# W_O split inside the heads of a transformer layer, and three output tiles computed between the last value tiles

## The chip, the cores and the metric

One NeuronCore of a Trainium2 chip runs the kernel. The metric is device time in microseconds of one launch; 3 runs of the kernel before took 1919.45, 1920.08 and 1920.7 us, median 1920.08.

## The reference

One post-norm transformer layer in float32 on x of 2048 tokens by 512 (d_model), 16 heads of 128, feed-forward width 2048:

```
q, k, v = x @ W_Q[h] + b_Q, x @ W_K[h] + b_K, x @ W_V[h] + b_V        # per head h
scores  = q @ k.T / sqrt(128), causal mask
z       = softmax(scores) @ v
x1      = layernorm(x + sum_h z[h] @ W_O[h] + b_O)
w_q     = sign(w) * (|w| >= 0.7 * mean|w|)                            # w1 and w2 made ternary
out     = layernorm(x1 + gelu(x1 @ w1_q.T + b1) @ w2_q.T + b2)
```

## The kernel before

Nearly all products are made of three passes: each float32 operand is split into a high part (rounded by the copy to fp32r) and a low part (value minus high part), and high*high, high*low and low*high are added in PSUM. The high part is a ScalarE copy, the low part a subtraction on VectorE or GpSimd. Three stages follow one another on all engines.

**Attention** (attention_stage). A head has 12 projection units (q, k, v for four groups of 512 tokens), 40 score tiles of 128 keys by up to 512 queries (TILES_IN; group g has 4(g+1) tiles, the last four of a group narrower), and 40 value tiles (kind pv, L877 to L879). A score tile goes: copy out of PSUM (ScalarE) and running maximum (VectorE), subtraction of the maximum (sub, L737), exponential (L629), high part (hi, L558), sum over keys (sum, VectorE), low part (lo, GpSimd, L542), value matmuls. The order on every engine is a list written by position: head_items gives each item a position in units of one score tile, 40 to a head; value tile i stands 25 positions behind its score tile, and what runs past position 40 falls into the next head's frame. Each engine walks the frame's list in order, with waits on semaphores. The last frame (last_frame) holds only what the last head left over: score tiles 31 to 39 and value tiles 6 to 39, with the last head's normalisation. There SP's queue also sends out the reciprocals of the sums and reads them back spread over the partitions (kind spread, L441 and L446), GpSimd multiplies z by them (norm, L549), and SP stores z to a DRAM scratch (L451).

**Work of the next stage inside the last frame.** W_O is loaded from its input in 8 parts of two heads (wo_load, L1018) into two buffers, each split by ScalarE (L1022) and VectorE (L1028) at positions 3.0 + 2.9n (wo_split). The z of output tile 0 is loaded (zt_load, L1010) and split at position 10.5 (L1033, L1037), and its 16 heads' matmuls ("fill", L1182 to L1184) stand at positions 12.5 + 1.3h, between the value tiles.

**Output projection** (projection_stage). 16 output tiles of 128 tokens; tiles 0 to 3 are group 0, and so on. A tile is 16 heads of three matmuls into one of two PSUM banks (tile_heads). The z of tile i+1 is loaded into the single buffer zt_raw once tile i's low part was made, split into one of two pairs of buffers (zt_hi_part, zt_lo_part) at the start of tile i's round. VectorE's round (vector, L1149 to L1118) adds x + b_O, makes the layernorm's statistics, one sixteenth of the ternary weights (L1154, L1161), and x1, which POOL's queue stores. SP loads z of tile 1 right behind the last head's store. A hardware loop runs over pairs of tiles.

**Feed-forward** (ffn_stage): four groups of 512 tokens; transposes, 16 pairs of products with gelu between, layernorm. Its first transposes stand ahead of output tile 15.

Of the kernel before, what the change touches and what calls it, by code (L numbers as in the profile page):

```python
# [17 lines left out]
F32 = mybir.dt.float32  # L18
# [6 lines left out]
P = 128  # L25
# [87 lines left out]
def head_items():  # L113
# [68 lines left out]
def last_frame(heads, parts):  # L182

    extra = [(0.2, ("wo_load", 0)), (0.3, ("wo_load", 1)), (0.4, ("zt_load",))]
    per = heads // parts
    for n in range(parts):
        extra.append((3.0 + 2.9 * n, ("wo_split", n)))
        if n + 2 < parts:
            extra.append((3.3 + 2.9 * n, ("wo_load", n + 2)))
    extra.append((10.5, ("zt_split",)))  # L190
    extra += [(12.5 + 1.3 * h, ("fill", h)) for h in range(heads)]
    return frame(False, True, extra)
# [70 lines left out]
def attention_stage(nc, sem, sbuf, banks, ident, H, T, DM, DH, xT, wq, wk, wv, bqkv, f1, f2, abs_sums, z_dram, rinv_dram):  # L263
# [6 lines left out]
    WO_PARTS = 8  # L270
# [12 lines left out]
    x_raw = sbuf.over("x_raw", [P, GROUPS, C, BANK], F32, "odd")  # L283
    f_raw = sb("odd", "f_raw", [P, DM])
# [6 lines left out]
    z_raw = sb("q", "z_raw", [P, 2, BANK])  # L291
    vt = sb("q", "vt", [P, BANK])
# [60 lines left out]
    f_summed = sem("f_summed")  # L353

# [11 lines left out]
    bank_ring = [n % SBANKS for n in pair_tiles]  # L366

# [29 lines left out]
    def for_heads(eng, run):  # L397
# [8 lines left out]
        run(Head(None, H), last_frame(H, WO_PARTS))  # L406
# [5 lines left out]
    def sync(sp, wo_load, zt_load):  # L412
# [22 lines left out]
        def run(frame_head, items):  # L435
            for d, it in items:
# [28 lines left out]
                elif kind == "f_load":  # L465
# [18 lines left out]
    def gpsimd(pool):  # L484
# [167 lines left out]
    def vector(dve, wo_lo_part, zt_lo_part):  # L652
# [19 lines left out]
        def run(frame_head, items):  # L672
            for d, it in items:
# [109 lines left out]
    def tensor(pe, fill):  # L783
# [6 lines left out]
        def run(frame_head, items):  # L790
            for d, it in items:
# [88 lines left out]
                elif kind == "tsum":  # L880
# [4 lines left out]
                    last.then_inc(tsum_full, 1)  # L885
                elif kind == "fill":
                    if n == 0:
# [3 lines left out]
                    fill(pe, n)  # L891
# [6 lines left out]
        z_stored=z_stored, f_summed=f_summed, stores=16 * GROUPS * H // 2)  # L898
# [20 lines left out]
def projection_stage(nc, sem, sbuf, banks, before, H, T, DM, F, x, wo, bo, w1T, w2T, abs_sums, w1_t, w2_t, z_dram,  # L919
                     x1_dram):  # L920
# [643 lines left out]
```

## Time and profile before

| what | value |
|---|---|
| median of 3 runs | 1920.08 us |
| profiled execution | 1919.84 us |
| its span, first to last instruction | 1918.2 us |
| mean granted TensorE clock | 0.990 |
| PE busy | 1864.3 us (97%) |
| DVE (VectorE) busy | 1574.3 us (82%) |
| ACT (ScalarE) busy | 1208.1 us (63%) |
| POOL (GpSimd) busy | 982.4 us (51%) |

PE is TensorE, SP the engine that issues most DMAs. A matmul's duration in a row includes its pipeline; consecutive ones start 0.23 us apart at full clock for 512 columns, so starts tell the pace. A wait in brackets behind an instruction is the idle time before it and what ended it.

### The profile page before, as it was taken

To read this page: it belongs to the slowest core of one execution; us is meant where nothing else is said; L and a number is where in the kernel's file an instruction comes from. 1 tells how busy PE (TensorE), PEld (TensorE's weight loads), DVE (VectorE), ACT (ScalarE), POOL (GpSimd) and SP (SyncE) were. 2 spreads that over 40 slices of the span, in tenths; PEclk is the share of its full clock that TensorE was granted. 3 is DMA by queue.
4 is the path that set the end of the run, shared out by engine and by line. 5 is a ranking of instruction groups with operands and counts; after the bars stand their busy time and mean duration, and the time that the engine had idled before them with its cause. 6 is when DMAs were issued, how large, how long until landed. Compare 5 with 4: busy or idle time off the path is not lost.

```text
span 1918.2 us, 33378 instructions
## 1 busy us (share of the span) xinstructions
PE 1864.3 (97%) x9132; PEld 1535.2 (80%) x9132; DVE 1574.3 (82%) x2834; ACT 1208.1 (63%) x2386; POOL 982.4 (51%) x905
## 2 busy tenths in 40 slices
PE   9999999999999999999999999999986799999998
PEld 7888888888888888888888888878864588888886
DVE  5989989999999898989989999899898566645554
ACT  5777777777777777777777777777776112222221
POOL 1657566666666665656656666666656222211110
PEclk9999999999999999999999999999999899999999
DMA  4102111211111120202111111021132555401100
GB/s 132 40 23 51 28 45 36 49 34 45 29 50 29 45 49 26 50 23 51 34 41 39 50 30 51 24 50 29 28 99 61 183 201 187 142 28 44 44 22 23
DMA packets 103063, 107.58 MB, mean 56 GB/s; under 512 B 16624, under 2 KB 73968, under 8 KB 100848
## 3 DMA queue, kind: packets, MB, share of 16 engines
q1 hardware_dynamic: 100944, 101.11, 18.7%
q0 software_dynamic: 1280, 4.20, 0.6%
q8 instruction: 78, 1.28, 0.3%
q14 instruction: 89, 0.73, 0.1%
q10 hardware_dynamic: 672, 0.26, 0.1%
HBM read 80.25 MB, written 25.30 MB: 55 GB/s over the span
## 4 chain that ended last, share of the span: by engine, by line
PE 91%; DVE 4%; issue 2%; DMA 2%; ACT 1%; SPq 0%; POOL 0%; DVEq 0%; ACTq 0%; POOLq 0%
PE bank L811 9%; PE bank L813 9%; PE bank L812 9%; PE bank L877 7%; PE bank L843 6%; PE bank L844 6%; PE bank L842 6%; PE bank L879 6%; PE bank L878 6%; PE bank L1442 3%; PE bank L1443 3%; PE bank L1182 3%; PE bank L1184 3%; PE bank L1183 3%; PE bank L1426 3%; PE bank L1427 3%
## 5 line engine op out<-in xcount | busy, mean ns | idle before, releaser
L542 POOL TENSOR_TENSOR lo_odd<-p_odd,p_hi 128x512 fp32r<-128x512 f32 (+1 forms) x352 | 394.7, 1133 | 296.7 <-DVE bank L745 115.7
L542 POOL TENSOR_TENSOR lo_even<-p_even,p_hi 128x512 fp32r<-128x512 f32 (+3 forms) x288 | 326.9, 1146 | 226.7 <-ACT p_hi L558 91.1
L811 PE MATMUL bank<-x_hi,w_hi 128*128 128x512 f32 x768 | 320.0, 417 | 1.4 <-DVE w_lo L662 1.3
L715 DVE TENSOR_TENSOR top<-bank,top 128x512 f32<-128x512 f32 (+2 forms) x528 | 309.2, 586 | 8.5 <-ACT p_odd L558 5.2
L813 PE MATMUL bank<-x_hi,w_lo 128*128 128x512 f32 x768 | 301.8, 393 | 0.0
L812 PE MATMUL bank<-x_lo,w_hi 128*128 128x512 f32 x768 | 300.8, 392 | 0.0
L877 PE MATMUL bank<-p_hi,v_hi 128*128 128x512 f32 (+3 forms) x640 | 249.9, 391 | 7.1 <-POOL lo_odd L542 2.9
L842 PE MATMUL bank<-q_hi,k_hi 128*128 128x512 f32 (+3 forms) x640 | 232.6, 363 | 1.2 <-DVE top L715 1.1
L879 PE MATMUL bank<-p_hi,v_lo 128*128 128x512 f32 (+3 forms) x640 | 233.8, 365 | 0.0
L843 PE MATMUL bank<-q_lo,k_hi 128*128 128x512 f32 (+3 forms) x640 | 233.0, 364 | 0.0
L844 PE MATMUL bank<-q_hi,k_lo 128*128 128x512 f32 (+3 forms) x640 | 232.8, 364 | 0.0
L737 DVE TENSOR_TENSOR p_odd<-p_odd,bank 128x512 f32<-128x512 f32 (+1 forms) x352 | 210.2, 597 | 23.6 <-PE bank L862 22.5
L629 ACT ACTIVATE p_odd<-p_odd 128x512 f32<-128x512 f32 (+1 forms) x352 | 198.6, 564 | 28.0 <-DVE p_odd L737 27.6
L558 ACT ACTIVATE p_hi<-p_odd 128x512 fp32r<-128x512 f32 (+1 forms) x352 | 199.1, 566 | 4.0 <-PE bank L879 2.4
L558 ACT ACTIVATE p_odd<-bank 128x512 f32<-128x512 f32 (+1 forms) x352 | 185.4, 527 | 24.7 <-PE bank L844 14.1
L737 DVE TENSOR_TENSOR p_even<-p_even,bank 128x512 f32<-128x512 f32 (+3 forms) x288 | 173.2, 601 | 17.8 <-PE bank L862 16.8
L629 ACT ACTIVATE p_even<-p_even 128x512 f32<-128x512 f32 (+3 forms) x288 | 163.7, 568 | 30.1 <-DVE p_even L737 29.9
L751 DVE TENSOR_TENSOR bank<-bank,p_odd 128x512 f32<-128x512 f32 (+1 forms) x280 | 165.3, 590 | 9.4 <-ACT p_odd L629 9.2
L813 PEld LDWEIGHTS bank<-x_hi,w_lo 128*128 128x128 f32 x768 | 144.1, 188 | 32.5
L558 ACT ACTIVATE p_even<-bank 128x512 f32<-128x512 f32 (+3 forms) x288 | 153.1, 532 | 25.7 <-PE bank L844 15.7
L558 ACT ACTIVATE p_hi<-p_even 128x512 fp32r<-128x512 f32 (+3 forms) x288 | 164.0, 570 | 2.7 <-PE bank L879 1.4
L811 PEld LDWEIGHTS bank<-x_hi,w_hi 128*128 128x128 f32 x768 | 145.8, 190 | 22.6 <-DVE w_lo L662 1.7
(124 smaller groups left out, 3990.4 us busy)
## 6 DMA issues: line engine op xcount, KB each, us to landing
rinv_all<-rinv_scratch SPq DMA_DIRECT2D x64, 256.0 KB, 4.0
z_scratch<-z_raw SPq DMA_DIRECT2D x64, 256.0 KB, 2.4
zt_raw<-z_scratch SPq DMA_DIRECT2D x16, 1024.0 KB, 4.8
w_raw<-in_wk SPq DMA_DIRECT2D x16, 256.0 KB, 3.1
w_raw<-in_wv SPq DMA_DIRECT2D x16, 256.0 KB, 3.5
f_raw<-in_w SPq DMA_DIRECT2D x16, 256.0 KB, 4.3
f_raw<-in_w2T SPq DMA_DIRECT2D x16, 256.0 KB, 2.6
wo_raw<-in_wo SPq DMA_DIRECT2D x8, 512.0 KB, 3.3
```

The source lines that it names most:

```text
L542: pool.tensor_tensor(slot(s, n, True)[:, 0:w], slot(s, n)[:, 0:w], p_hi[:, n % PRING, 0:w].bitcast(F32), ALU.subtract).then_inc(lo_done, 1)
L558: return nc.scalar.activation(out, src, ACT.Copy)
L629: nc.scalar.activation(s[:, 0:w], s[:, 0:w], ACT.Exp, scale=SCALE).then_inc(exp_done, 1)
L737: dve.tensor_tensor(s[:, 0:w], s[:, 0:w], shift[:, columns(n)], ALU.subtract).then_inc(sub_done, 1)
L811: nc.tensor.matmul(out[:], w_hi[:, col, c, :], x_hi[:, c, blk], start=(c == 0), stop=False)
L812: nc.tensor.matmul(out[:], w_hi[:, col, c, :], x_lo[:, c, blk], start=False, stop=False)
L813: last = nc.tensor.matmul(out[:], w_lo[:, col, c, :], x_hi[:, c, blk], start=False, stop=(c == C - 1))
L842: nc.tensor.matmul(out[:, 0:w], k_hi[:, keys], q_hi[:, g % 2, qs], start=True, stop=False)
L843: nc.tensor.matmul(out[:, 0:w], k_hi[:, keys], q_lo[:, g % 2, qs], start=False, stop=False)
L844: last = nc.tensor.matmul(out[:, 0:w], k_lo[:, keys], q_hi[:, g % 2, qs], start=False, stop=(kt < 4 * g))
L877: nc.tensor.matmul(z_ps[:, cols], v_hi[:, keys], hi, start=(kt == 0), stop=False)
L879: nc.tensor.matmul(z_ps[:, cols], v_lo[:, keys], hi, start=False, stop=end).then_inc(pv_done, 1)
```

## The change

- W_O is split once per head inside the frames of heads 1 to 15: load of 256 KB into f_raw, ScalarE makes wo_high (in the place of vt), GpSimd wo_low, SP stores both to a DRAM scratch wo_dram. Head 0 is split in the last frame on ScalarE and GpSimd. In the last frame the split W_O is loaded straight into place by 8 DMAs issued by ScalarE, 1.8 positions apart (7.75 MB instead of 4).
- Output tiles 0, 1 and 2 are computed inside the last frame. Their z is split in four pieces of four heads each; the low parts by GpSimd for tile 0, alternately VectorE and GpSimd for tiles 1 and 2. Heads are taken in the order 1 to 15, then 0. Of tile 2, heads at positions from 33.8 on stand behind the last value tile.
- z of tiles 3 and 4 is loaded in the last frame once tile 0 is finished, tile 3 split at its end; later z tiles are loaded two ahead into two buffers. Output tiles use four PSUM banks instead of two. The thresholds' sum moves into the last frame. The projection's loops are written out. In the feed-forward stage banks and the place of xt_hi and xt_lo change.

```diff
+    for n, (pos, kind) in enumerate(((2.2, "wo_load"), (6.0, "wo_hi"), (6.9, "wo_lo"), (8.6, "wo_store"))):
+        put(pos, kind)
...
+TAIL_TILES = 3
+PIECES = 4
+WO_LOADS = 8
+
+PIECE_LO = (("pool", "pool", "pool", "pool"), ("dve", "pool", "dve", "pool"), ("dve", "pool", "dve", "pool"))
+TAIL = dict(wo=0.05, wo_step=1.8, wo0=3.5, zt=(0.5, 11.0, 17.5), hi=(4.4, 12.9, 22.0), hstep=1.2, lo=0.05,
+            fill=(4.1, 15.0, 25.0), step=1.1, thr=22.0, zt3=20.5, split3=33.5)
...
+def last_frame(heads):
+
+    extra = [(TAIL["wo"] + TAIL["wo_step"] * n, ("wo_get", n)) for n in range(WO_LOADS)]
+    extra += [(0.2, ("wo_raw0",)), (TAIL["wo0"], ("wo_first",)), (0.4, ("bo_load",))]
+    for i in range(TAIL_TILES):
+        extra.append((TAIL["zt"][i], ("zt_load", i)))
+        for n in range(PIECES):
+            extra += [(TAIL["hi"][i] + TAIL["hstep"] * n, ("zp_hi", i, n)),
+                      (TAIL["hi"][i] + TAIL["hstep"] * n + TAIL["lo"], ("zp_lo", i, n))]
+        extra += [(TAIL["fill"][i] + TAIL["step"] * n, ("fill", i, h)) for n, h in enumerate(fill_heads(heads))]
+    extra += [(TAIL["zt3"], ("zt_load", TAIL_TILES)), (TAIL["zt3"] + 0.1, ("zt_load", TAIL_TILES + 1)),
+              (TAIL["split3"], ("zt_split", TAIL_TILES))]
+    extra += [(TAIL["thr"], ("thr",)), (13.0, ("ft_load", 0)), (22.0, ("x_load", 0)), (22.5, ("x_load", 1))]
     return frame(False, True, extra)
...
                 elif kind == "wo_load":
+                    if frame_head.reg is None and frame_head.add == 0:
+                        continue
+
+                    head.wait(sp, f_summed, 2, 0)
+                    sp.dma_start(f_raw[:], wo[head.index(), :, :]).then_inc(wo_in, 16)
+                elif kind == "wo_store":
...
+                    head.wait(sp, wo_low_ready, 1, 0)
+                    h = head.index()
+                    sp.dma_start(wo_dram[h, 0, :, :], wo_high[:].bitcast(F32)).then_inc(wo_stored, 16)
+                    sp.dma_start(wo_dram[h, 1, :, :], wo_low[:].bitcast(F32)).then_inc(wo_stored, 16)
...
+                elif kind == "wo_lo":
...
+                    head.wait(pool, wo_high_ready, 1, 0)
+                    pool.tensor_tensor(wo_low[:], f_raw[:], wo_high[:].bitcast(F32), ALU.subtract
+                                       ).then_inc(wo_low_ready, 1)
...
+                elif kind == "wo_hi":
...
+                    head.wait(act, vx_full, GROUPS, 0)
+                    head.wait(act, wo_in, 16, 0)
+                    hi_part(wo_high[:], f_raw[:]).then_inc(wo_high_ready, 1)
...
+    SPLIT_IN = {i: {4: 1, 5: 2}.get(i, i - 2) for i in range(TAIL_TILES + 1, TILES)}
+    SPLIT_IN[TAIL_TILES] = 0
...
+    def wo_get(act, n):
+
+        hs = slice(max(1, n * 2), n * 2 + 2)
+        act.dma_start(wo_t[:, hs, :, :].bitcast(F32), wo_dram[hs, :, :, :].rearrange("h s e d -> e h s d")
+                      ).then_inc(wo_loaded[n], 16)
...
+    def zt_load(sp, i):
+        to = place(i)[0] if i < TAIL_TILES else later_raw(i)
+        if TAIL_TILES <= i < TAIL_TILES + 2:
+
+
+            sp.wait_ge(out_full, 1)
+        elif i >= TAIL_TILES + 2:
+
+            sp.wait_ge(z_lo_ready, i - 1 - TAIL_TILES)
...
+    def zt_hi_part(act, i):
+        act.wait_ge(z_loaded[i % 4], i // 4 * 16 + 16)
+
+        act.wait_ge(out_full, i - 1)
+        nc.scalar.activation(zt_hi[i % 2][:], later_raw(i)[:], ACT.Copy).then_inc(z_hi_ready, 1)
...
         dve.wait_ge(before["pv_done"], before["all_tiles"])
+        for s in before["z_stored"]:
+            dve.wait_ge(s, before["stores"])
+
+        for i in range(TILES):
+            if i == TILES - 1:
+                before_last()
+            for tile in range(TAIL_TILES + 1, TILES):
+                if SPLIT_IN[tile] == i:
+                    zt_lo_part(dve, tile)
...
+        for i in range(TAIL_TILES, TILES):
+            if i == TILES - 1:
+                before_last()
+
+            pe.wait_ge(z_lo_ready, i - TAIL_TILES + 1)
+            if i >= 4:
+
+                pe.wait_ge(r_ready, i - 3)
+            for h in range(H):
+                head_product(pe, i, h, h == 0, h == H - 1)
```

## Rows read from the trace of the kernel before

**Rows 1.** Page, the span in 40 slices: TensorE busy and its granted clock.
```profile
PE   9999999999999999999999999999986799999998
PEclk9999999999999999999999999999999899999999
```
**Rows 2.** Busy time by stretch: us, engines busy (instructions), clock, DMA share, GB/s.
```profile
640.00:728.10 88.10, 88.10 (x447) 72.77 (x446) 81.27 (x148) 66.97 (x138) 55.88 (x52) 1.00 0.16 40
...
1418.80:1480.90 62.10, 44.74 (x189) 33.17 (x187) 58.17 (x89) 44.70 (x79) 42.37 (x33) 0.92 0.29 97
1480.90:1500.60 19.70, 0.35 (x2) 0.30 (x2) 2.52 (x4) 3.79 (x3) 2.79 (x2) 0.61 0.46 134
1500.60:1506.00 5.40, 5.36 (x14) 4.22 (x14) 4.71 (x14) 0.78 (x2) 0.00 (x0) 0.54 0.75 252
1506.00:1657.00 151.00, 150.90 (x672) 124.89 (x671) 99.08 (x174) 28.29 (x27) 43.42 (x28) 1.00 0.55 194
```
**Rows 3.** TensorE's waits, 1390 to 1600: us in total, times, longest.
```profile
PE bank L1182 <- DVE zt_lo L1037: 21.4, 2, 19.0
```
**Rows 4.** The chain that ended last, 1470 to 1510: start, us, what.
```profile
1486.10 1.53 POOL z_raw L549
1487.64 0.39 SPq L451
...
1488.62 7.64 DMA zt_raw<-z_scratch
1496.35 1.92 ACT zt_hi L1033
1498.29 2.30 DVE zt_lo L1037
```
**Rows 5.** TensorE in order of time, output tile 1's 1st and 13th matmul.
```profile
1500.64 0.80 PE L1182 MATMUL bank<-wo_hi,zt_hi 128*128 128x512 f32 x1 [18.96 <-DVE zt_lo L1037]
...
1505.77 0.39 PE L1182 MATMUL bank<-wo_hi,zt_hi 128*128 128x512 f32 x1
```
**Rows 6.** VectorE in order of time, two consecutive rounds of the output projection.
```profile
1644.72 0.69 DVE L1149 TENSOR_TENSOR r_t<-bank,xb_t 128x512 f32<-128x512 f32 x1 [2.65 <-PE bank L1184]
...
1649.79 0.55 DVE L1118 TENSOR_SCALAR x_t<-r_t,mv,small 128x512 f32<-128x512 f32 x1
...
1655.60 0.69 DVE L1149 TENSOR_TENSOR r_t<-bank,xb_t 128x512 f32<-128x512 f32 x1 [2.56 <-PE bank L1184]
```
**Rows 7.** Last frame: groups (us, mean ns, idle before, releasers), then order of time.
```profile
L1028 DVE TENSOR_TENSOR wo_lo<-wo_raw,wo_hi 128x1024 fp32r<-128x1024 f32 x8 | 13.4, 1670 | 0.0
L1037 DVE TENSOR_TENSOR zt_lo<-zt_raw,zt_hi 128x2048 fp32r<-128x2048 f32 x1 | 3.3, 3283 | 0.0
...
L542 POOL TENSOR_TENSOR lo_odd<-p_odd,p_hi 128x512 fp32r<-128x512 f32 (+3 forms) x19 | 23.1, 1241 | 7.1 <-DVE bank L745 4.2 <-ACT p_hi L558 1.6 <-DVE bank L751 1.2
L542 POOL TENSOR_TENSOR lo_even<-p_even,p_hi 128x512 fp32r<-128x512 f32 (+3 forms) x12 | 16.4, 1376 | 11.7 <-DVE bank L751 7.3 <-DVE bank L745 3.1 <-ACT p_hi L558 1.2
...
1429.34 2.03 DVE L1028 TENSOR_TENSOR wo_lo<-wo_raw,wo_hi 128x1024 fp32r<-128x1024 f32 x1
...
1430.24 2.27 POOL L542 TENSOR_TENSOR lo_even<-p_even,p_hi 128x512 fp32r<-128x512 f32 x1
```
**Rows 8.** DMA issues, 1414 to 1426: count, KB each, us to landing.
```profile
zt_raw<-z_scratch SPq DMA_DIRECT2D x1, 1024.0 KB, 6.7
```
**Rows 9.** A steady head, instructions in order of time, from three engines.
```profile
710.90 0.60 ACT L558 ACTIVATE z_raw<-bank 128x512 f32<-128x512 f32 x1 [0.27 <-PE bank L879]
...
714.10 1.58 POOL L549 TENSOR_TENSOR z_raw<-z_raw,rinv_all 128x512 f32<-128x512 f32 x1
715.63 2.56 POOL L542 TENSOR_TENSOR lo_even<-p_even,p_hi 128x512 fp32r<-128x512 f32 x2
...
719.35 0.47 PE L877 MATMUL bank<-p_hi,v_hi 128*128 128x512 f32 x1
```

More of the change, by code:

```diff
@@ L1096, in scalar @@
     def scalar(act, before_last):
-        act.wait_ge(before["pv_done"], before["all_tiles"])
-        def pair(it, least, before_last=None):
-            for p in range(2):
-                if p == 1 and before_last:
-                    before_last()
-                i = it * 2 + p
-                if not (isinstance(it, int) and i == TILES - 1):
-                    after(act, out_full, i, 2 * least + p)
-                    zt_hi_part(act, i + 1, 1 - p)
-                if not (isinstance(it, int) and i == TILES - 1):
-                    root_of(act, i)
@@ L1115, in finish, with sum_parts @@
+    def sum_parts(dve):
+        dve.tensor_reduce(sums[:], abs_sums[:], AX_X, ALU.add).then_inc(sums_ready, 1)
+    def finish(dve, i):
         post_norm(nc, dve, var, r0, t1, t2, rstd, ln_chain, i * 5, root, root_ready, i + 1)
[L1117 to L1118 removed]
+        if i >= 2:
+            dve.wait_ge(x1_stored[i % 2], i // 2 * 16)
+        dve.tensor_scalar(x1_t[:, i % 2, :], r_t[:], mv[:, 0, 0:1], rstd, ALU.subtract, ALU.mult
@@ L1170, in vector @@
-        for_pairs(dve, pair, before_last)
-    def tile_heads(pe, it, p, heads):
-        for h in heads:
-            if isinstance(it, int) and it == 0 and p == 0 and h % HP == 0:
-                pe.wait_ge(wo_lo_ready, h // HP + 1)
-            if isinstance(it, int) and it == 0 and p == 0 and h == 0:
-                pe.wait_ge(z_lo_ready, 1)
-            a_hi, a_lo = zt_hi[p][:, h, :], zt_lo[p][:, h, :]
-            nc.tensor.matmul(out_ps[p][:], a_hi, wo_hi[:, h, :], start=(h == 0), stop=False)
-            nc.tensor.matmul(out_ps[p][:], a_hi, wo_lo[:, h, :], start=False, stop=False)
-            last = nc.tensor.matmul(out_ps[p][:], a_lo, wo_hi[:, h, :], start=False, stop=(h == H - 1))
-            if h == H - 1:
-                last.then_inc(out_full, 1)
@@ new lines, in head_product, with tail_product @@
+    def head_product(pe, i, h, first, end):
+        a_hi, a_lo = place(i)[1][:, h, :], place(i)[2][:, h, :]
+        w_hi, w_lo = wo_t[:, h, 0, :], wo_t[:, h, 1, :]
+        nc.tensor.matmul(out_ps[i % 4][:], a_hi, w_hi, start=first, stop=False)
+        nc.tensor.matmul(out_ps[i % 4][:], a_hi, w_lo, start=False, stop=False)
+        last = nc.tensor.matmul(out_ps[i % 4][:], a_lo, w_hi, start=False, stop=end)
+        if end:
+            last.then_inc(out_full, 1)
+    def tail_product(pe, i, h):
+        order = fill_heads(H)
+        if i == 0:
+            if h == 0:
+                pe.wait_ge(wo_first_lo_ready, 1)
+            elif h == 1 or h % 2 == 0:
+                pe.wait_ge(wo_loaded[h // 2], 16)
+        if h == 1 or h and h % HP == 0:
+            pe.wait_ge(piece_lo_ready[PIECE_LO[i][h // HP]], lo_rank(i, h // HP))
+        head_product(pe, i, h, h == order[0], h == order[-1])
```

424 lines of the change are left out of this document (226 added, 198 removed).

## The prediction

> **What bounds the kernel now.** I read the slices of the span first: TensorE's digit is 9 nearly everywhere, with a hole in slices 30 to 32, where the granted clock dips too [rows 1]. Then the table of stretches: through the steady heads TensorE is busy in all of 88.1 us per head, while VectorE has 81.3, ScalarE 67.0 and GpSimd 55.9 [rows 2]. So those heads run at TensorE's pace, and only there could new work on the others cost anything. The last frame (1418.8 to 1480.9) is the opposite: TensorE is busy 44.7 of 62.1 us, VectorE 58.2. Next come 19.7 us in which nothing computes, and 5.4 us at a granted clock of 0.54. From 1506.0 on TensorE is full again [rows 2].
>
> The waits name the hole: 21.4 us for zt_lo, in two waits, the longest 19.0 [rows 3]. The chain of waits says why: the last value tile ends at 1480.9, and tile 1's z is loaded behind the last head's normalisation on SP's queue: normalisation at 1486.10, store at 1487.64, z load 7.64, high part 1.92, low part 2.30 [rows 4]. Tile 1 covers tokens of the first group, whose z was stored long before; only the queue's order makes it wait. Its first 12 matmuls then take 5.13 us [rows 5], 0.43 each, at a granted clock of 0.54: the engine had stood still, and runs at 1.2 GHz, the lower of its two levels.
>
> **The end, after the last value tile.** Take T0 as its end, 1480.9 before. Before, 15 output tiles (720 matmuls) followed it. A tile takes 10.88 us (r_t of consecutive tiles at 1644.72 and 1655.60 [rows 6]), so a matmul 0.227 and a head's three 0.68. After, tiles 0 and 1 are through, and by the written order 8 of the 16 heads of tile 2 are left, then 13 tiles: 648 matmuls. So 72 x 0.227 = 16.3 us of work leaves this part and goes into the last frame's holes.
>
> The wait of 19.7 us goes if tile 3 is ready in time. Its z is loaded once tile 0 is finished, its high part needs tile 1 finished; 1.92 + 2.30 = 4.2 us [rows 4]. Behind tile 1 TensorE still has some 9 heads and 3 narrow value tiles, about 7 us: hidden, with 3 us to spare. The slow start goes with the standstill: 12 matmuls took 5.13 us (1500.64 to 1505.77 [rows 5]) instead of 2.72: 2.4 us.
>
> What is late next is VectorE. Its loop over all 16 tiles now waits for every z store, which I put 8 us behind T0 (before: SP's store at 1487.64, and landing by a quarter of the four times larger z load of 7.64 another 1.9, so 9 behind [rows 4]; the transpose of the last sums now stands some 3.5 us ahead of T0 instead of 2.5). One round is 5.6 us (r_t at 1644.72, x1 written from 1649.79 for 0.55 [rows 6]), a z split 2.3 more. Tile 4's high part sits on ScalarE behind round 0's root, so its low part is ready at T0 + 8 + 4.3 + 1.9 + 2.3 = 16.5. TensorE arrives at T0 + 5.5 + 10.9 = 16.4. I charge 0.5 us here, 3 at most, if the stores land 3 later. Round by round VectorE needs 5.6 to 7.9 us against 10.9, so it has caught up some seven tiles later; the x, weight and z loads lie between rounds. Loading two ahead beyond that is worth 0: the stretch to 1657 was full before [rows 2].
>
> **The last frame: does it stretch?** Position by position in the frame's list, against one engine's row durations:
> - VectorE loses eight W_O low parts (13.4 us) and one z low part (3.3) [rows 7], gains 4 quarter splits of 0.6 (a quarter of 2.30 [rows 4]; up to 1.2 each beside GpSimd): 58.2 - 16.7 + 3 = 44.5. No longer the bound.
> - ScalarE: W_O's eight copies go; three more z tiles come at 1.92 each and 8 load issues at some 0.4 (SP's take 0.39 [rows 4]). Even with nothing taken off, 44.7 + 9 = 54 of 62. Hidden; of the loads only the first waits, and for things done.
> - GpSimd gains W_O's first low part and 8 of the 12 quarters, 9 x 1.27 = 11.4 us (two take 2.56 back to back [rows 9]) on 42.4 busy, minus some 4 us by which its instructions were longer beside VectorE's W_O parts (2.27 for one [rows 7]): 49.8 of 62.1. It becomes the tight one in places.
> - SP's new loads (3 z tiles, x, first ternary part) wait for s_full, ring slots, out_full; behind them stand spread and norm of the last group, ten positions later. Hidden.
>
> Up to position 15 GpSimd must do lo 9 to 20 (nine at 1.27, three narrower ones 2.2 together), one norm (1.58 [rows 9]), W_O's first low part and four quarters: 21.6 us, plus some 2.3 of waiting (it waited 18.8 us in the frame before, 7.1 + 11.7 [rows 7]): 1442.7. TensorE has 18.6 us of work there, so it idles some 5. Then positions 15 to 20.6: TensorE 3.5 of value work and 12 heads of 0.68, 11.9 us. 20.6 to 25: GpSimd five lo and two quarters 8.8, one of them ahead already: 7.8. From 25 to T0: TensorE 5.5 + 14 x 0.68 = 15.0. Sum: T0 = 1477.4. I add 1.6 for the start of tile 0, which waits on a 1 MB z load among W_O's: the z load took 6.7 us among the W_O loads before [rows 8] and ends near 1426, its quarters 1.8 later, while TensorE is there at 1424; half of that wait falls into VectorE's own slack. T0 = 1479, two us earlier than before. Bounds: TensorE's own stretches alone add up to 52 to 53 us, T0 = 1471.7; the upper end is in the rivals.
>
> The Trainium skill ("SBUF — State Buffer", section "SBUF: two separate sides") says that GpSimd and a VectorE instruction with two SBUF inputs lock one port pair, so that one stands until the other is through. This trace agrees: GpSimd's instruction of 2.27 at 1430.24 started inside VectorE's of 2.03 from 1429.34 [rows 7], and took 1.0 longer than its like. By that rule alone each of VectorE's four quarters can hold GpSimd up once more: 4 x 1.27 = 5 us, and T0 would come near 1484.
>
> **The steady heads.** Fifteen heads get a load, a ScalarE copy (0.6), a GpSimd subtraction (1.27) and two stores. In the head shown, GpSimd normalises at 714.10 and does the lo part of a value tile at 715.63 to 716.9; TensorE takes that tile at 719.35 [rows 9]. 1.27 of the 2.4 us of slack is used, 0.9 to 1.1 stays. ScalarE and SP have the time; DMA share is 0.16 [rows 2], and W_O adds 0.75 MB per head of 88 us (9 GB/s to 38). I take 0; below 0 it can't go, since TensorE is full; the upper end is the whole subtraction, 15 x 1.27 = 19 us, and the row is nearest to 0.
>
> **The sum.** 19.7 (standstill) + 2.4 (clock) + 16.3 (work moved into holes) + 2 (T0) - 0.5 (tile 4) = 39.9 us. The profiled execution took 1919.84, 0.24 under the median of 1920.08, so the forecast is 1880.
>
> **Rivals.**
> 1. GpSimd bounds the last frame. Its idle time there was 18.8 us in waits for VectorE and ScalarE [rows 7]; if it stays and the 49.8 come on top, T0 = 1487.4: 8.4 us lost, 1888.5. For: four splits among wide lo parts, W_O and z loads crowding the reciprocals' round trip. Against: most of that idle time was VectorE running late on W_O parts.
> 2. The holes fill entirely: T0 = 1471.7, 1872.5. Needs the z load early and no wait on a sum.
> 3. The steady heads pay: between half a us and 1.27 per head, 1888 to 1899, if lo parts behind wo_lo arrive after TensorE.
> 4. Slower than before: ScalarE's new copy stands in front of copies and exponentials of every head and waits for the W_O load. ScalarE is at that place at 710.90, copying z ahead of that group's normalisation; if SP issued the load only behind the normalisation at 714.10 [rows 9], ScalarE would stand for at least 3.2 us in each head, x 15 = 48: 1880 + 48 = 1928. It decides from (39.9 + 3.8) / 15 = 2.9 us per head. Against: the load stands ahead of that group's steps in SP's list and waits for a sum that was read ten positions before.
> 5. The change doesn't do what it says: tile 3's split comes late on ScalarE or VectorE and a wait of up to 10 us remains: 1890.
>
> **How the numbers follow.** Forecast (1874 to 1887) 62 in 100, rival 1 17, rival 2 6, rival 3 9, rival 4 2, rival 5 4. 1873 to 1892 leaves out most of rival 2, the far part of 3, and 4, with 2 in 10 at most. A change below 0.2% (3.8 us) counts as none, about what can be told from nothing: faster 0.96, same 0.01, slower 0.03.
>
> **What would show it.** Right: the row of steady heads unchanged (TensorE 88.1 of 88.1); no wait for zt_lo over 3 us; T0 within 1474 to 1484, and the first ternary part and r_t of tile 0 some 8 us behind it; TensorE at clock 1.00 through T0; output tiles 10.9 us apart up to the end of the stage. Wrong: waits for lo_odd or lo_even above 10 us in the last frame (rival 1), any wait over 0.5 us per steady head (3, 4), a wait ahead of tiles 3 to 5 beyond 3 us (5).

## The result, and the profile after

The changed kernel took 1890.92 us (median of 4 runs, 1889.63 to 1894.09), the kernel before 1919.82 beside it: a ratio of 0.9852, 95% interval 0.9836 to 0.9867. It is faster, by 28.9 us, and inside the range of 1873 to 1892, with 1.1 us to spare; it is outside the 1874 to 1887 to which the prediction gave 62 in 100. It is not the 39.9 us of the forecast of 1880: some 11 us are missing, and the experiments are about them. The profiled execution took 1890.5 us (span 1888.7, mean granted clock 0.996), so against the forecast 10.5 us are to be found.

The page's slices, which answer to [rows 1]: TensorE's hole is down to one digit of 8, and the dip of the granted clock no longer shows at this width.

```profile
PE   9999999999999999999999999999998999999998
PEclk9999999999999999999999999999999999999999
```

The table of stretches, which answers to [rows 2]. Columns: stretch, its length, busy us (instructions) of TensorE, its weight loads, VectorE, ScalarE and GpSimd, granted clock, DMA share, GB/s.

```profile
640.00:728.10 88.10, 88.10 (x448) 72.79 (x447) 81.42 (x148) 67.48 (x139) 57.42 (x54) 1.00 0.18 49
1418.80:1440.00 21.20, 13.54 (x58) 10.52 (x58) 13.61 (x25) 11.91 (x25) 12.04 (x11) 0.84 0.76 267
1440.00:1487.10 47.10, 44.42 (x206) 35.53 (x206) 34.59 (x61) 30.87 (x59) 38.36 (x32) 1.00 0.57 200
1487.10:1506.00 18.90, 18.09 (x80) 14.62 (x79) 10.91 (x19) 3.89 (x4) 6.13 (x5) 1.00 0.39 102
1506.00:1638.80 132.80, 131.04 (x587) 108.42 (x586) 98.39 (x181) 25.66 (x29) 28.86 (x27) 1.00 0.60 204
```

Four things stand here. The steady head is what it was: 88.10 of 88.10. The standstill of 19.7 us is gone. The last value tile now ends at 1487.1 (T0), not at 1479. And the idle time sits in the first 21 us of the last frame, where TensorE is busy 13.54 of 21.20 us at a clock of 0.84, while the DMA engines move 267 GB/s; VectorE, ScalarE and GpSimd all have a third of the time free or more, so none of them is full there. TensorE's waits from 1415 to 1640, in place of the 21.4 us of [rows 3] (us in total, times, longest):

```profile
PE bank L1298 <- POOL zt_lo L1209: 5.9, 1, 5.9
PE bank L1298 <- DVE zt_lo_even L1236: 2.6, 2, 1.8
PE bank L987 <- POOL lo_odd L616: 1.2, 3, 0.5
PE bank L994 <- DVE total L864: 1.1, 1, 1.1
```

5.9 us for tile 0's first low quarter, 2.6 us in two waits for the low parts of tiles 4 and 6. The long one is named after GpSimd. The chain that ended last shows who was late (start, us, what):

```profile
1413.60 1.58 POOL z_raw L623
1415.20 4.22 DMA z_scratch<-z_raw
1419.44 8.69 DMA zt_raw<-z_scratch
...
1428.21 0.64 ACT zt_hi L1203
...
1428.92 1.28 POOL zt_lo L1209
...
1430.33 0.76 PE bank L1298
1431.10 0.43 PE bank L1299
```

z's load took 8.69 us; the forecast put 6.7 [rows 8] and a landing near 1426. It landed at 1428.1. GpSimd worked for 1.28 us of the 5.9. Behind the wait matmuls start 0.43 us apart, as after the standstill before [rows 5]: TensorE had stood still for 5.9 us and runs at 1.2 GHz until 1434.5. The eight matmuls of 512 columns and three of 256 from 1430.33 to 1434.52 take 4.19 us instead of 8 x 0.227 + 3 x 0.11 = 2.15, so 2.0 us more.

What shared the DMA engines, 1414 to 1426 (count, KB each, us to landing):

```profile
wo_t<-wo_scratch ACTq DMA_DIRECT2D x2, 1024.0 KB, 10.1
zt_raw<-z_scratch SPq DMA_DIRECT2D x1, 1024.0 KB, 8.7
wo_t<-wo_scratch ACTq DMA_DIRECT2D x1, 512.0 KB, 4.2
z_scratch<-z_raw SPq DMA_DIRECT2D x1, 256.0 KB, 4.2
f_raw<-in_wo SPq DMA_DIRECT2D x1, 256.0 KB, 4.4
bo_all<-in_bo SPq DMA_DIRECT2D x1, 256.0 KB, 6.7
rinv_scratch<-rinv SPq DMA_DIRECT2D x1, 2.0 KB, 5.8
```

The W_O loads stand on ScalarE's queue, z's on SP's. The queues did not keep them apart. The Trainium skill says so as well ("DMA: Bandwidth & Descriptors", section "Issuing engines are not separate DMA queues"): transfers started by different engines run on the same 16 DMA engines and interleave. The trace agrees, with 8.7 us for z's load here and 4.8 to 5.3 in the experiments that move a W_O load away from it.

Behind T0, VectorE in order of time:

```profile
1486.61 2.29 DVE L1236 TENSOR_TENSOR zt_lo_k<-zt_raw,zt_hi_k 128x2048 fp32r<-128x2048 f32 x1 [1.80 <-ACT zt_hi_k L1216]
...
1496.19 0.69 DVE L1274 TENSOR_TENSOR r_t<-bank,xb_t 128x512 f32<-128x512 f32 x1 [7.02 <-DMA z_scratch<-z_raw]
...
1502.01 2.29 DVE L1236 TENSOR_TENSOR zt_lo_even<-zt_first,zt_hi_even 128x2048 fp32r<-128x2048 f32 x1 [0.29 <-ACT zt_hi_even L1216]
```

Tile 3's low part was done at 1488.9, no matmul waited for it. VectorE then stood 7.02 us for the last z store, began round 0 at T0 + 9.1 (forecast 8), and had tile 4's low part ready at T0 + 17.2 (forecast 16.5).

### The profile page after: what moved, and what is told of

It reads as the page before. It is cut to its first block, busy times and chain, and to the rows that moved or that the text cites. A ratio compares the mean times of both kernels' runs of the same rounds, so it can differ in the third digit from the quotient of the medians.

```text
span 1888.7 us, 33227 instructions
## 1 busy us (share of the span) xinstructions
PE 1859.4 (98%) x9132; PEld 1532.5 (81%) x9132; DVE 1560.7 (83%) x2826; ACT 1207.9 (64%) x2403; POOL 995.3 (53%) x929
## 4 chain that ended last, share of the span: by engine, by line
PE 91%; DVE 3%; DMA 3%; issue 1%; ACT 1%; POOL 1%; SPq 0%; DVEq 0%; ACTq 0%; POOLq 0%
PE bank L921 9%; PE bank L923 9%; PE bank L922 9%; PE bank L987 7%; PE bank L953 7%; PE bank L954 7%; PE bank L989 7%; PE bank L952 6%; PE bank L988 6%; PE bank L1567 3%; PE bank L1568 3%; PE bank L1551 3%; PE bank L1552 3%; PE bank L1298 2%; PE bank L1299 2%; PE bank L1300 2%
## 5 line engine op out<-in xcount | busy, mean ns | idle before, releaser
L821 DVE TENSOR_TENSOR top<-bank,top 128x512 f32<-128x512 f32 (+2 forms) x528 | 308.8, 585 | 10.3 <-ACT p_odd L643 7.2
L643 ACT ACTIVATE p_odd<-bank 128x512 f32<-128x512 f32 (+1 forms) x352 | 185.8, 528 | 25.0 <-PE bank L954 16.3
```

What stands on the lines that cost most here:

```text
L643: return nc.scalar.activation(out, src, ACT.Copy)
```

## The experiments

Positions are those of the frame's list, 40 to a head; one is about 1.7 us here. T0 is given on the changed kernel's time axis: the profiles' first value matmul lies between 56.99 and 59.04 us (57.80 in the changed kernel), and that offset, nothing of the last frame, is taken off.

Executions of one kernel lie 2 to 5 us apart. By their times and intervals only three of these kernels differ from the changed one: the one with two tiles is slower, the last two are faster. What the other edits did is read from their traces. Those scatter as well: two kernels further down leave the whole last frame as it is, and in them z's load took 8.3 and 8.7 us, TensorE's wait behind it 5.4 and 5.7, and T0 was 1486.3 and 1487.3.

**Where does the start of tile 0 go?** Four kernels, each with one edit of the changed kernel. In the first, z's load goes ahead of W_O's second load. (The wait for the projection units, which stood ahead of b_O's load, stands ahead of z's instead, here and in every later kernel that moves b_O.)

```diff
-    extra = [(TAIL["wo"] + TAIL["wo_step"] * n, ("wo_get", n)) ...]
+    extra = [(pos, ("wo_get", n)) for n, pos in enumerate((0.05, 3.2, 5.0, 6.6, 8.2, 9.8, 11.4, 13.0))]
-    (0.4, ("bo_load",))
+    (12.0, ("bo_load",))
```

> Only the order of loads in the last frame changes: b_O is loaded at position 12 instead of 0.4, and the W_O loads stand at 0.05, 3.2, 5.0 ... 13.0 instead of 0.05 + 1.8n, so that tile 0's z has little beside it. Theory A (the z load of tile 0, 8.7 us among 2.5 MB of W_O, head 0's raw W_O and b_O, blocks ScalarE's queue and with it everything up to position 15): z lands in 5 to 6 us, near 1424; the wait of 5.9 us ahead of output tile 0 falls to 1 to 2.5 us, the slow clock behind it goes, the last value tile ends 4 to 6 us earlier (1481 to 1483), time about 1886. Theory B (GpSimd's nine added instructions bound the frame): the wait shortens, but the last value tile still ends near 1487, time within 1 us of 1890.9.

Measured: 1888.89 us, ratio 0.9838 (0.9822 to 0.9855). z's load took 5.3 us and TensorE's wait fell from 5.9 to 2.4, and the granted clock from 1420 to 1452 is 1.00 instead of 0.89. T0 is 1483.9, 3.2 us earlier. The waits of the last frame and the first tiles behind it:

```profile
PE bank L1299 <- DMA wo_t<-wo_scratch: 3.1, 1, 3.1
PE bank L1299 <- POOL zt_lo L1210: 2.4, 1, 2.4
PE bank L1299 <- DVE zt_lo_even L1237: 2.3, 2, 1.5
```

The cause is shown: with W_O's second load issued 0.2 us behind z's instead of 2.8 us ahead of it, the third 5.5 us behind instead of 0.7, and b_O gone, the same 1 MB of z takes 3.4 us less. But a wait of 3.1 us for a W_O load turned up in its place, at 1447.3.

```diff
-TAIL = dict(..., hi=(4.4, ...), ..., fill=(4.1, ...)
+TAIL = dict(..., hi=(6.8, ...), ..., fill=(6.5, ...)
```

> Loads as in the changed kernel; tile 0's four pieces start at position 6.8 instead of 4.4 and its heads' products at 6.5 instead of 4.1. Theory A: ScalarE, VectorE and TensorE run on while z lands at 1428; no wait over 1 us for tile 0's low part; the last value tile ends 3 to 5 us earlier, and TensorE has more to do behind position 20, time 1886 to 1888. Theory B: the same eight quarters and W_O's head on GpSimd, so the end stays near 1487 and the time within 1 us of 1890.9.

Measured: 1889.46 us, 0.9837 (0.9820 to 0.9853); its profiled execution took 1891.2, T0 is as in the changed kernel. TensorE waited 5.0 us for the same quarter, now until 1431.9 instead of 1430.3. z's load took 8.7 us again, and ScalarE's split began 0.3 us after it landed. The rest is GpSimd's order: it stood 3.89 us for VectorE, then did three low parts of the scores, and only then the quarter. GpSimd in order of time:

```profile
1426.80 2.50 POOL L616 TENSOR_TENSOR lo_odd<-p_odd,p_hi 128x512 fp32r<-128x512 f32 x2 [3.89 <-DVE bank L851]
1429.26 1.28 POOL L616 TENSOR_TENSOR lo_even<-p_even,p_hi 128x512 fp32r<-128x512 f32 x1
1430.48 1.28 POOL L1209 TENSOR_TENSOR zt_lo<-zt_raw,zt_hi 128x512 fp32r<-128x512 f32 x1
```

Theory A missed. T0 stayed, as Theory B said, but not because GpSimd had no time left. Moving the consumer without the load gained nothing.

```diff
-PIECE_LO = (("pool", "pool", "pool", "pool"), ...
+PIECE_LO = (("dve", "dve", "dve", "dve"), ...
```

> Tile 0's four low parts on VectorE instead of GpSimd, nothing else. Theory B (GpSimd bound): 4 x 1.27 = 5 us leave the tight engine, the last value tile ends 3 to 5 us earlier, time near 1887. Theory A: the wait for the z load stays at 5 to 6 us (0.6 less for the piece itself), the end within 1.5 us of 1487, time 1890 to 1892.

Measured: 1888.81 us, 0.9838 (0.9822 to 0.9855). The wait is 4.9 us instead of 5.9: the quarter takes VectorE 0.69 us and GpSimd 1.28. T0 is 1486.0, 1.1 us earlier, which is about as much as T0 moves between traces of the same last frame. The 3 to 5 us that Theory B asks for are not there: GpSimd is not the bound. The time came out below the 1890 of Theory A; in this trace the wait ahead of tile 4 is absent as well, and why is not shown.

```diff
-TAIL_TILES = 3
+TAIL_TILES = 2
```

> TAIL_TILES = 2: tiles 0 and 1 in the last frame, tile 2 behind it like the later ones. If holes are left for the third tile's work (my sum: 24 of its 48 matmuls move into the frame, the rest stands behind the last value tile either way), its 8 heads ahead of T0 cost nothing extra there and the time rises by up to 24 x 0.227 = 5.4 us plus a wait for tile 2's split, which now has nothing behind tile 1 to hide in (4.2 us): 1897 to 1901. If the frame was already full at three tiles (rival: TensorE-bound from position 25 on), the last value tile ends about 5.4 us earlier and only the 4.2 us of the split show: 1893 to 1896.

Measured: 1900.30 us, 0.9897 (0.9881 to 0.9914), 9.4 us slower than with three tiles, though T0 is 8 us earlier. The wait for tile 0 is as before, 5.9 us; behind T0 the waits grow:

```profile
PE bank L1298 <- DVE zt_lo_even L1236: 4.9, 2, 3.6
PE bank L1298 <- DVE zt_lo_k L1236: 4.5, 1, 4.5
```

T0 gained 8 us. From T0 to the first feed-forward product it now takes 169.0 us instead of 151.8, 17.2 more: 5.4 for the 24 matmuls of tile 2 that left the frame, 6.8 for waits (9.4 against 2.6), and some 5 for the lower clock behind the two long ones (3.5 behind 4.46 us of waiting, 1.6 behind 3.64, by the distance of the tiles' starts). 17.2 less the 8.1 gained at T0 is 9.1, against the 9.4 between the medians. The rival's count left the waits and the clock out. So the third tile earns its place twice: it fills holes, and it gives VectorE time before TensorE asks for the next low parts.

**Is the last stage a matter of one split?** VectorE stands idle for 7 us just before its rounds, so tile 4's split could go there.

```diff
+    SPLIT_IN[TAIL_TILES + 1] = 0
...
         dve.wait_ge(before["pv_done"], before["all_tiles"])
+        zt_lo_part(dve, TAIL_TILES + 1)
         for s in before["z_stored"]:
```

> Tile 4's split is taken out of ScalarE's and VectorE's round 1: its high half becomes ScalarE's first copy of the last stage, its low half (2.3 us on VectorE) stands ahead of VectorE's wait for the last z store, in the stretch in which the changed kernel's VectorE waits 7.02 us for that store. Theory D (the last stage lost 2.6 us to waits ahead of tiles 4 and 6, because VectorE's first rounds of 8 to 9 us carry a split each and are late by the store): the waits of TensorE for zt_lo_even fall from 2.6 us to below 0.5, the stretch from the last value tile to the first FFN matmul from 151.8 to about 149.5, the time is 1888.5. Rival (the first round's start alone decides, the split only fills a gap further on): the waits only move to tiles 5 and 7, time within 0.5 us of 1890.9.

Measured: 1891.37 us, 0.9852 (0.9836 to 0.9869): nothing. Tile 4's wait is gone, tile 6 waits 2.89 us instead of 1.76. Its split still stands at the head of round 4, behind rounds that take 6 to 10 us, and TensorE, no longer held at tile 4, comes 1 us earlier. The rival was right about this kernel. Whether it was right about VectorE's load is the next run: tiles 6 and 7 a round earlier too.

```diff
-    SPLIT_IN = {i: {4: 1, 5: 2}.get(i, i - 2) for i in range(TAIL_TILES + 1, TILES)}
+    SPLIT_IN = {i: {4: 0, 5: 2, 6: 3, 7: 4}.get(i, i - 2) for i in range(TAIL_TILES + 1, TILES)}
```

> Tile 4's split ahead of the wait for the last z store as in the run before, and also tile 6's split from round 4 to 3 and tile 7's from 5 to 4; tile 5 stays in round 2, the others two rounds ahead. With tile 4's alone the wait moved to tile 6 (2.9 us in place of 2.6). Theory D2 (each split must end before TensorE comes to its tile; the work per round is 8 to 9 us against 10.9 us of a tile, so with each of the first four a round earlier none is late): no wait for zt_lo_even over 0.5 us, the stretch after T0 149.5 us, time 1888.5. Rival (VectorE's rounds 0 to 3 hold more than TensorE gives time for, wherever the splits stand): 2 to 3 us of waits turn up at tile 5, 7 or 8, time within 0.5 us of 1890.9.

Measured: 1887.93 us, 0.9834 (0.9819 to 0.9849), 3.0 us below the changed kernel, and the trace has the same gain behind T0. The stretch from 1486.5, its T0, to 1637.0 (columns as above):

```profile
1486.50:1637.00 150.50, 150.50 (x673) 124.85 (x673) 110.91 (x202) 29.44 (x33) 34.69 (x32) 1.00 0.56 192
```

TensorE is busy in all of it. From T0 to the first feed-forward product are 148.6 us, against 151.8 in the changed kernel. VectorE, in order of time: each low part is now done before TensorE comes to its tile (tile 4 by 1496.4, tile 6 by 1521.5, tile 7 by 1529.9).

```profile
1494.15 2.29 DVE L1236 TENSOR_TENSOR zt_lo_even<-zt_first,zt_hi_even 128x2048 fp32r<-128x2048 f32 x1 [5.62 <-ACT zt_hi_even L1216]
...
1519.25 2.29 DVE L1236 TENSOR_TENSOR zt_lo_even<-zt_first,zt_hi_even 128x2048 fp32r<-128x2048 f32 x1 [0.28 <-ACT zt_hi_even L1216]
...
1527.60 2.29 DVE L1236 TENSOR_TENSOR zt_lo_k<-zt_raw,zt_hi_k 128x2048 fp32r<-128x2048 f32 x1 [0.62 <-ACT zt_hi_k L1216]
```

So the last stage's 2.6 us were a matter of order, not of VectorE's capacity.

**Can the loads of the last frame be ordered so that nobody waits?** Which transfer delays z's load, first: b_O alone moved.

```diff
-    (0.4, ("bo_load",))
+    (16.0, ("bo_load",))
```

> Only b_O's load (256 KB written, ahead of z's load in SP's order) is moved from position 0.4 to 16; the W_O loads stay. Theory A (z's load took 8.7 us because of everything that shares the DMA engines with it; with both b_O and the second W_O load out of the way it took 5.3): b_O is a quarter of the 1 MB of a W_O load, so z's load falls only to about 7.8 us, the wait ahead of tile 0 from 5.9 to about 5, T0 moves 1 us earlier, time 1890. Rival (what counts is SP's own queue, in which b_O stands directly ahead of z's load and whose packets go first): the load falls to 5.3 us, the wait to 2.5, T0 3 us earlier, time 1888 or less, since the W_O loads then come as early as in the changed kernel and nobody waits for one.

Measured: 1890.21 us, 0.9847 (0.9831 to 0.9864). z's load took 7.7 us instead of 8.7, the wait was 4.7, T0 did not move (1487.3). b_O's 256 KB cost some 1.0 us, where the six kernels that have it ahead of z's load show 8.3 to 9.1 us for that load; the other 2.4 us of the first run go with W_O's second and third load, which it moved too. The rival asked for 5.3 us: it is what is in flight, not the place in SP's queue.

W_O's loads between the two orders, b_O at 16:

```diff
+    for n, pos in enumerate((0.05, 3.2, 4.5, 5.8, 7.1, 8.4, 9.7, 11.0))
```

> W_O loads at positions 0.05, 3.2, 4.5, 5.8, 7.1, 8.4, 9.7, 11.0 and b_O at 16. The earlier run with the loads up to 13 cut the wait for tile 0's low half to 2.4 us but had 3.1 us for a W_O load at 1447.3. Theory A (two waits in a row on one resource, the DMA engines: the first tile's data and W_O's): the wait for z stays at about 2.5, the wait for W_O goes (last load issued some 3 us earlier), T0 about 1481, 3 us ahead of that run, the last stage pays about 2.3 for tile 4 still; time 1886 to 1887. Rival (total DMA bandwidth up to position 13 is the limit, so whatever order only moves the wait): PE's waits for wo_t and zt_lo together stay at 5 us or more, time 1888.5 to 1891.

Measured: 1889.40 us, 0.9847 (0.9831 to 0.9863), T0 1484.0. The wait for W_O is gone and the one for tile 0 is 2.1 us, but others grew: 1.7 us for p_even and 1.7 for lo_odd, 1.0 and 1.2 in the changed kernel. ScalarE stood 3.50 us in its order for z of the second tile (2.80 in the changed kernel), and the scores behind it came late. The waits up to T0 are 1.4 us shorter than in the first run and T0 is the same: here the granted clock was 0.95 from 1420 to 1452, there 1.00.

Nearly the same order with b_O and the first load of F (512 KB) out of the way:

```diff
+    for n, pos in enumerate((0.05, 3.2, 4.6, 6.0, 7.4, 8.8, 10.2, 11.6))
-    (16.0, ("bo_load",)) ... (13.0, ("ft_load", 0))
+    (23.0, ("bo_load",)) ... (24.0, ("ft_load", 0))
```

> W_O loads at 0.05, 3.2, 4.6, 6.0, 7.4, 8.8, 10.2, 11.6; b_O from 0.4 to 23; the first load of F's first matrix (512 KB) from 13 to 24. In the two earlier reorderings z's second tile took 8.2 to 11.4 us beside these loads, ScalarE stood 3.4 to 7.1 us behind it in order, and the gain at tile 0 was given back. Theory A2 (every load of the last frame pays for what is in flight with it, and ScalarE's order hands the delay to the scores): with F's and b_O's loads away z's second tile lands in 7 us or less, ScalarE's wait at tile 1 falls to 1.5, no wait for wo_t over 1 us; T0 about 1481 to 1482.5 (start offset as in the changed kernel), time 1885.5 to 1887. Rival (W_O's 7.5 MB alone fill the DMA engines up to position 13): the waits stay, T0 about 1484, time 1888 to 1889.

Measured: 1890.37 us, 0.9839 (0.9824 to 0.9855), T0 1486.0. The second tile's z still took 9.7 us with both gone. This one missed: what was left beside that z load were a 256 KB store of z and W_O's loads, two issued 4.5 and 2.7 us ahead of it and one 2.6 us behind.

Everything at once, on the order with b_O at 16:

```diff
-PIECE_LO = (("pool", "pool", "pool", "pool"), ...
+PIECE_LO = (("dve", "dve", "dve", "dve"), ...
...
+    SPLIT_IN[TAIL_TILES + 1] = 0
...
+        zt_lo_part(dve, TAIL_TILES + 1)
```

> The load order of the run beside it, tile 0's four low parts on VectorE, and tile 4's split ahead of the wait for the last z store. If the three causes (start of tile 0 late, GpSimd in tile 0's chain, tile 4's split) are separate, their gains add: 3 to 5 us at the start, 1.3 for VectorE, 2.3 in the last stage, time 1883 to 1885 against 1890.9, T0 about 1480 and no wait for zt_lo_even. Rival (VectorE's later rounds take back what an earlier start gives, as with two tiles): T0 is earlier but the waits ahead of tiles 4 to 7 grow by the same, time 1887 or more.

Measured: 1892.51 us, 0.9862 (0.9846 to 0.9879), the highest median of the kernels with three tiles (its interval overlaps that of the changed kernel), T0 1487.2: no gain is left. TensorE's waits in it, and ScalarE in order of time:

```profile
PE bank L973 <- DVE p_even L844: 5.3, 1, 5.3
PE bank L1301 <- DVE zt_lo_even L1238: 2.7, 1, 2.7
PE bank L1301 <- DVE zt_lo L1211: 1.8, 1, 1.8
```

```profile
1448.75 0.63 ACT L1205 ACTIVATE zt_hi_k<-zt_in_k 128x512 fp32r<-128x512 f32 x1 [7.07 <-DMA zt_in_k<-z_scratch]
```

Because TensorE was earlier, z of the second tile was asked for earlier, at 1437.4, right among W_O's last loads. It took 11.4 us. ScalarE stood 7.07 us for it, VectorE stood for ScalarE, and the running scores stood for VectorE. What tile 0 had won was given back at tile 1.

The kernel that uses all of this: the four splits moved forward, W_O's loads at 0.05 to 11.6 with b_O at 23 and F at 24, and:

```diff
-PIECE_LO = (("pool", "pool", "pool", "pool"), ...
-TAIL = dict(..., hi=(4.4, 12.9, 22.0), ..., fill=(4.1, 15.0, 25.0), ...
+PIECE_LO = (("dve", "pool", "dve", "pool"), ...
+TAIL = dict(..., hi=(4.9, 13.3, 22.0), ..., fill=(5.0, 15.0, 25.0), ...
```

> Both of these, plus tile 0's low parts half on VectorE and tile 0's splits 0.5 positions later, its products 0.9 later. If the causes add: T0 1480 to 1482 and 149.5 us behind it, time 1882.5 to 1885, against 1890.9 of the changed kernel. Rival (what is won up to T0 is taken back by VectorE and ScalarE in the first rounds, as with all of them together before, where 5.3 us of waiting for p_even replaced the others): a wait of over 2 us for p_even, or for zt_lo_even, and 1887 or more.

Measured: 1884.91 us (5 runs, 1883.93 to 1886.61), ratio 0.9816 (0.9803 to 0.9830), 6.0 us faster than the changed kernel, clear of its interval, and the lowest median of all. T0 is 1484.2, 2 to 4 us later than expected; no wait for any zt_lo_even. What is left in it, up to T0:

```profile
PE bank L988 <- POOL lo_even L617: 4.1, 2, 3.7
PE bank L1300 <- DVE zt_lo L1210: 1.6, 1, 1.6
```

GpSimd in order of time shows the 3.7 us: its list has the normalisation, which needs the spread reciprocals, ahead of the low part that TensorE wants.

```profile
1436.93 1.52 POOL L624 TENSOR_TENSOR z_raw<-z_raw,rinv_all 128x512 f32<-128x512 f32 x1 [4.65 <-DMA rinv_all<-rinv_scratch]
1438.41 1.26 POOL L617 TENSOR_TENSOR lo_even<-p_even,p_hi 128x512 fp32r<-128x512 f32 x1
```

The clock fell to its lower level behind that wait too (granted 0.60 from 1440 to 1444), so there were some 5 us to be had. One more try at them: W_O's loads from the third on 0.6 later, and tile 1 later.

```diff
-TAIL = dict(..., hi=(4.9, 13.3, 22.0), ..., fill=(5.0, 15.0, 25.0), ...
+TAIL = dict(..., hi=(4.9, 14.6, 22.0), ..., fill=(5.0, 16.4, 25.4), ...
...
+    for n, pos in enumerate((0.05, 3.2, 5.2, 6.6, 8.0, 9.4, 10.8, 12.2))
```

> The best kernel so far with W_O's third to last load 0.6 positions later each (0.05, 3.2, 5.2, 6.6, 8.0, 9.4, 10.8, 12.2), tile 1's splits from 13.3 to 14.6, its products from 15.0 to 16.4, tile 2's from 25.0 to 25.4. In that kernel what is left of waiting up to T0 is 1.6 us for tile 0 and 3.7 us for lo_even, because GpSimd stood 4.65 us in order behind rinv_all (the 2 KB store ahead of it took 6.1 us to land, 3.4 where W_O's third load was issued at the same time or later). Theory A2: the 2 KB store lands in 4 us or less, GpSimd's wait for rinv_all falls below 2.5, the wait for lo_even below 1.5, T0 2 us earlier, time 1883. Rival (W_O's bytes fill the DMA engines up to 1446 in any order, and each reordering only picks who waits): another wait of 2 us or more turns up (p_even, wo_t or zt_lo_k), T0 moves by less than 1 us, time 1884.5 to 1886.

Measured: 1885.39 us (1883.44 to 1888.14), 0.9822 (0.9808 to 0.9835), the same as the kernel before it within what can be told. The 2 KB store landed in 3.5 us, lo_even's wait fell to 1.5, and then:

```profile
PE bank L995 <- DVE total L865: 4.5, 2, 3.4
PE bank L1300 <- DVE zt_lo L1210: 1.6, 1, 1.6
```

T0 moved 0.6 us, to 1483.6. The mechanism of each single wait was as thought; the sum obeyed the rival. From 1418.8 to T0 TensorE's waits add up to 10.3 us in the changed kernel; with b_O alone moved they are 9.7, in the first reordering 8.8, and in the later ones, in the order told here, 7.5, 9.6, 10.8, 8.2 and 8.8. Who waits changes from order to order, and none came below 7.5 us. The waits alone don't give T0: the last kernel waits 0.6 us longer than the one before it, yet its T0 is 0.6 us earlier, at a granted clock of 1.00 instead of 0.95 from 1420 to 1452. W_O's 7.75 MB and z of tiles 0 and 1, 1 MB each, come in between 1414 and 1456, at 301 to 337 GB/s from 1420 to 1452 in these kernels, with the DMA engines' busy share at 0.85 to 0.98, and TensorE has too little other work in its list then. That the bytes themselves are the bound is the reading that fits all these orders; a kernel with fewer bytes of W_O was not run, so it is not shown. Nor did any run move W_O's first load, which goes out just ahead of the store that z's load waits for: that store took 3.9 to 4.2 us to land in all of them and 2.8 in the kernel before.

## Why the prediction was right, and by how much it was not

**The standstill (19.7) and the slow start behind it (2.4): right.** Neither is there; tile 3's low part was done 1.8 us behind T0, with tile 2's heads still to come. Rival 5 did not happen.

**The work moved into holes (16.3): right.** Output tiles stay 10.9 us apart, and eight heads of tile 2 are left at T0. From T0 to the end of the span it was 437.3 us before; less 19.7, 2.4 and 16.3 that is 398.9. The kernel in which nothing waits behind T0 took 1884.9 - 1486.5 = 398.4.

**The steady heads (0): right.** The row of [rows 2] came back as 88.10 of 88.10, with GpSimd busy 57.4 instead of 55.9. Over all heads it holds too: the first wait of the last frame, for p_odd, ended at 1419.7 before and ends at 1419.6 now, on the common axis. 15 subtractions and copies cost nothing. Rivals 3 and 4 are out.

**T0 two us earlier (+2): wrong, 8.1 us off, and this is most of the miss.** The step that failed is the start of tile 0, "I add 1.6". It took the 6.7 us of [rows 8] for z's load. Before, that load ran beside W_O parts of half the bytes; the change sends nearly twice as many, starts them at the frame's first position, and puts b_O beside them. The load took 8.7 and landed at 1428.1, 2.1 us late. The wait was 5.9 us, 4.3 more than charged: 2.1 for the load, and 2.2 because the working found a wait of 3.8 us and charged 1.6, as half was to fall into VectorE's slack. TensorE stood all of it. 2.0 us more are the lower clock behind it, which the prediction left out although [rows 5] had shown it for the standstill: it had taken TensorE's clock for 1.00 through T0. The matmuls of position 15 started at 1451.2 instead of 1444.3, 7 us late, of which these two make 6.3; from there to T0 the working held within 1.2 us (one of its sums is 0.2 high: 3.5 + 12 x 0.68 is 11.7, not 11.9).

That the rest of that stretch fits is in part luck. The working gave TensorE 5 us of other idle time up to position 15 and put it down to GpSimd. From 1418.8 to 1451.2 the matmuls are worth 18.8 us at full clock (18.6 forecast), the wait and the clock took 7.9, and 5.7 us of other idle time are left; but only 0.46 us of TensorE's waits there were for a low part of the scores. GpSimd was not full: it stood 6.33 us in its order for tile 0's first quarter, where the working gave it 2.3 us of waiting in all.

```profile
1428.92 1.27 POOL L1209 TENSOR_TENSOR zt_lo<-zt_raw,zt_hi 128x512 fp32r<-128x512 f32 x1 [6.33 <-ACT zt_hi L1203]
```

Of the prediction's own signs of being right three failed here: a wait for zt_lo over 3 us (5.9), T0 outside 1474 to 1484 (1487.1), and a granted clock below 1.00 ahead of T0 (0.84 up to 1440).

**Tile 4 (0.5, "3 at most"): undersized.** From T0 to the end of the span 401.6 us were measured and 399.4 forecast, 2.2 more, in two places: 0.81 ahead of tile 4 and 1.76 ahead of tile 6. The prediction asked when VectorE reaches tile 4 and then let it catch up "some seven tiles later"; it did not ask about tile 6, whose split stood in a round behind. VectorE's rounds, put at 5.6 to 7.9 us, began 6.4 to 9.1 us apart up to tile 7's split. Forecast and measurement: 10.5 us apart, 8.1 at T0 and 2.2 here.

**Rival 1 named the time and not the cause.** Its T0 of 1487.4 is met within 0.3 us, yet its mark, waits above 10 us for lo_odd and lo_even, is absent: they are 1.2 and 0.5 us. In the stretch up to 1440 GpSimd is busy 12.04 of 21.20 us. Its against-line was right; of its for-line the crowding by W_O and z loads was real (the reciprocals' 2 KB store took 5.8 us), but what it held up for TensorE was z's load.

**The port pair.** In the frame up to 1480.9 GpSimd's low parts of 512 columns took 1329 and 1353 ns on the mean, against 1439 and 1590 in the kernel before (columns as in [rows 7], before first):

```profile
L542 POOL TENSOR_TENSOR lo_odd<-p_odd,p_hi 128x512 fp32r<-128x512 f32 x13 | 18.3, 1439 | 4.2 <-DVE bank L745 4.2
L542 POOL TENSOR_TENSOR lo_even<-p_even,p_hi 128x512 fp32r<-128x512 f32 x9 | 14.2, 1590 | 9.1 <-DVE bank L751 4.7 <-DVE bank L745 3.1 <-ACT p_hi L558 1.2
...
L616 POOL TENSOR_TENSOR lo_odd<-p_odd,p_hi 128x512 fp32r<-128x512 f32 x13 | 17.0, 1329 | 0.7 <-ACT p_hi L643 0.7
L616 POOL TENSOR_TENSOR lo_even<-p_even,p_hi 128x512 fp32r<-128x512 f32 x9 | 11.9, 1353 | 2.9 <-ACT p_hi L643 1.8 <-DVE bank L851 1.2
```

The longest of the quarter splits on GpSimd took 1.79 us beside VectorE's instead of 1.3, and VectorE's own four took 0.68, 0.69, 0.99 and 1.61. The Trainium skill's rule ("SBUF — State Buffer", section "SBUF: two separate sides"), that one of the two stands until the other's instruction is through, agrees with this trace, but by it T0 would have come near 1484 through GpSimd's waiting; it came later through a DMA. On the eight quarters of tiles 1 and 2 the lock added 0.5 us to GpSimd and 1.2 to VectorE, not 5. The prediction had also taken GpSimd's own 1.27 us for what a VectorE quarter of 0.7 can hold it up.

## What to carry to other kernels

A transfer's duration read from a trace holds for what was in flight with it: when a change moves bytes into the same stretch, size the load again, for each load of that stretch, and add the slow clock behind any wait it may cause. An engine that takes its list in order passes a late load on to everything behind it, so a load moved out of one wait is likely to end in the next; count TensorE's waits over the whole stretch, not the one you mend. And when a producer's work per round is shorter than its consumer's round, a late item is cured by its place in the order, for all the items that follow, not for the first alone.

## What the runs showed of the hardware that was not expected

- Landing time grows far with what is in flight. 1 MB of z took 4.8 to 5.3 us where W_O's second load was issued behind it, 7.7 where it had been issued 2.6 us ahead, 8.3 to 9.1 with b_O as well, and up to 11.6 among W_O's last loads.
- A 2 KB store is hit in the same way: issued at 1424.56 the next step on it could start at 1430.38, 5.8 us later; the same pair some 30 us on, as W_O's last load lands, is 1.4 us apart. SP in order of time:

```profile
1424.56 0.33 SPq L478 DMA_DIRECT2D rinv_scratch<-rinv  x1
1430.38 0.33 SPq L483 DMA_DIRECT2D rinv_all<-rinv_scratch  x1
...
1455.41 0.33 SPq L478 DMA_DIRECT2D rinv_scratch<-rinv  x1
1456.82 0.33 SPq L483 DMA_DIRECT2D rinv_all<-rinv_scratch  x1
```

- Short waits cost clock as well, and their length alone does not tell. Behind 5.9 us TensorE ran at its lower level for 4.2 us, behind 4.46 and 3.7 too; yet with waits of 2.4 and 3.1 us in the stretch from 1420 to 1452 the granted clock was 1.00 in one kernel, and in another, where TensorE had run for 10 us without a wait, a wait of 2.1 us was followed by a first matmul of 0.80 us, matmuls 0.43 us apart until 1441.7, and a granted clock of 0.78 from 1440 to 1444.
